# Long cross attention: the output product, the addition of the kept rows and the store done once for a pair of batches

## The chip, the cores and the metric

The kernel runs on one core of a Trainium2 chip. Its engines are TensorE (PE, with the weight loads shown apart as PEld), VectorE (DVE), ScalarE (ACT), GpSimd (POOL) and the DMA queue of SyncE (SP). The metric is the time of one execution in microseconds (us), as the median of several runs. Beside them there is one execution recorded by the profiler, from which all rows come.

## The reference

Two blocks, each of a cross attention, a self attention or state-space layer, and a mixture of experts. All work on x of 32 batches x 64 positions x 128 features. The change lies in the second block's cross attention, over a context of 1601 keys for each batch:

```
x = x + _L1_xattn_ref(_layernorm(x), ctx_1024, ctx_1024, Wq, bq, Wk, bk, Wv, bv, Wo, bo)

q = (x @ Wq.T + bq) / sqrt(8);  k = ctx @ Wk.T + bk;  v = ctx @ Wv.T + bv      # 16 heads of 8
out = softmax(q @ k.T) @ v                                                      # per batch and head
return out @ Wo.T + bo
```

What follows it is a self attention over the 64 positions (names attn_...), which reads this result, x_after, in tiles of 128 rows, two batches each.

## The kernel before, in words

`cross_attention_phase` handles one batch after another (32 batches of 64 queries). Batches 2 to 29 are in a hardware loop that has an even and an odd batch in its body; 0, 1, 30 and 31 stand outside it. Each engine goes through a written list of steps (`PE_ORDER`, `ACT_ORDER`, `DVE_ORDER`), the same for every batch. `steps` leaves out of a list what a batch doesn't have: batch 0 has nothing of a batch before it to finish (`finish=False`), and batch 31 prepares no next one (`prep=False`).

While batch b is attended, the keys, values and row maxima of batch b + 1 are prepared, and batch b - 1 is finished. The steps on TensorE are, by their letters:

- K, V (lines 2204, 2208): keys and values of batch b + 1, products of the context with the weights.
- A (line 2220), 32 of them: a first pass of the scores of batch b + 1, from which VectorE takes row maxima (line 2099); after the last one VectorE takes the negated maximum over all parts (line 2103).
- M (line 2225): these maxima are turned by TensorE, and VectorE spreads them into the queries of the next batch (line 2111).
- S (line 2243), 26 of them: the scores of batch b, for whose exponentials ScalarE is called (line 2009).
- P (line 2258), 13 of them with eight products each: exponentials times values, with 32 weight columns.
- D (line 2265): the denominators of batch b - 1. VectorE inverts them (line 2118) and multiplies (line 2120) into `o_n`.
- O (line 2270): the output product of batch b - 1, four matmuls with 64 weight columns; each appears as two records in the trace, as all matmuls on 32-bit floats here. VectorE adds the kept rows of x (step y, line 2129) into `y`, and SP stores 64 rows (line 1788).

The end of a batch in the list of TensorE reads `... S23 V3 A31 O0 S24 S25 M0 P8 P9 P10 P11 P12`. A, K, V, D, O and M share a ring of four PSUM banks by their place in the list, and `wait_for_slot` makes each wait for the reader of what was last in its bank. Tensor `y` has two halves, one for the even and one for the odd batch; the PSUM output goes to partitions 0 to 63 or 64 to 127 in the same way.

SP's queue is in order. For a batch it loads the context of batch b + 2, copies the keys of batch b + 1 in two halves (line 1847), and then stores batch b - 1, for which it waits until `out_ready` counts it. Behind batch 31's share stand the next phase's loads (lines 307 and 279), which first wait for `space_free`, that is, for the first scores of batch 31.

Of the kernel before, what the change touches and what calls it, by code (L numbers as in the profile page):

```python
# [16 lines left out]
P = 128  # L17
# [1567 lines left out]
def cross_attention_phase(nc, block, retired, side, before, dr, name, *, x_in, out):  # L1585
# [45 lines left out]
    with ExitStack() as st:  # L1631
# [44 lines left out]
        o_bias = sb("o_bias", [P, P])  # L1676
# [11 lines left out]
        o_n = sb("o_n", [P, 2 * Q])  # L1688
        y = sb("y", [P, P])
# [75 lines left out]
        stored = [sem(f"stored{n}") for n in range(2)]  # L1765
# [13 lines left out]
        def steps(order, prep, finish):  # L1779
# [5 lines left out]
        def store(sp, b, par):  # L1785
            sp.wait_ge(out_ready, b + 1)
            sp.sem_inc(wait_carried, 1)
            sp.dma_start(ov[b] if isinstance(b, int) else ov[bass.ds(b, 1)].rearrange("a q d -> (a q) d"),
                         y[par * S:(par + 1) * S]).then_inc(stored[par], 16)

        def rows_stored(sp, n):
            for par in range(2):
                sp.wait_ge(stored[par], 16 * n)

        def finish_stores(sp):
            store(sp, B - 1, 1)
            rows_stored(sp, TILES)
# [9 lines left out]
        def _(sp):  # L1807
# [45 lines left out]
            def batch(b, par, prep, finish):  # L1853
# [5 lines left out]
                if finish:  # L1859
                    store(sp, b - 1, 1 - par)  # L1860
# [109 lines left out]
        def _(act):  # L1970
# [79 lines left out]
            def batch(b, par, prep, finish):  # L2050
                for kind, u in steps(ACT_STEPS, prep, finish):
# [13 lines left out]
        def _(dve):  # L2065
# [50 lines left out]
            def normalise(b, src):  # L2116
# [3 lines left out]
                nc.vector.tensor_tensor(o_n[:], o_sb[:], r_sb[:], ALU.mult).then_inc(o_normed, 1)  # L2120

            def finish_out(b, par, src):
                dve.wait_ge(out_in_psum, b + 1)
                if not (isinstance(b, int) and b < 2):

                    dve.wait_ge(stored[par], (b - par) * 8)
                half = slice(par * S, (par + 1) * S)
                tile = x_res[half, b // 2] if isinstance(b, int) else x_res[half, bass.ds(tile_of(b, par), 1)].rearrange("p a d -> p (a d)")
# [4 lines left out]
            def tile_of(b, par):  # L2133
                return pair[0] if par == 0 else pair[0] - 1
# [8 lines left out]
            def batch(b, par, prep, finish):  # L2143
                for kind, u in steps(DVE_STEPS, prep, finish):
# [6 lines left out]
                    if kind == "r":  # L2151
                        normalise(b - 1, slot("D"))
                    if kind == "y":
                        finish_out(b - 1, 1 - par, slot("O"))
# [11 lines left out]
            normalise(B - 1, ring[:, 0])  # L2166
            finish_out(B - 1, 1, ring[:, 1])

        @block.tensor
        def _(pe):  # L2170
            def released(kind, n, u):
# [10 lines left out]
                if kind == "O":  # L2182
                    pe.wait_ge(out_ready, n + 1)

            def wait_for_slot(kind, u, b, prep, finish):

                at = RING.index((kind, u))
                there = {s for s in steps(PE_STEPS, prep, finish)}
                same = [m for m in range(len(RING)) if m % SLOTS == at % SLOTS]
                here = [m for m in same if m < at and RING[m] in there]  # L2190
                if here:
                    k, v = RING[here[-1]]
                    released(k, b - 1 if k in "DO" else b + 1, v)
                elif not (isinstance(b, int) and b == 0):
                    k, v = RING[same[-1]]
                    if k in "DO" and isinstance(b, int) and b == 1:
                        k, v = RING[[m for m in same if RING[m][0] not in "DO"][-1]]
# [310 lines left out]
```

## Time and profile before

| | us |
|---|---|
| runs, median of 3 | 1671.7 (1666.22 to 1672.33) |
| profiled execution | 1669.47 |
| its span, first to last instruction | 1667.7 |
| busy: PE / PEld | 1564.3 / 1255.3 |
| busy: DVE / ACT / POOL | 1131.3 / 966.8 / 598.7 |

The span is the recorded part of the profiled execution. Busy times overlap between engines, so the engine whose busy time fills a stage is the one to look at, and gaps in it are looked up in the list of waits. The mean granted clock of TensorE was 0.972 of its full speed. The long cross attention fills the stretch from about 446 to 1296 us.

### The profile page before, as it was taken

The page shows a single profiled execution, that of the slowest core. Times are in us where ns is not written, and L with a number is a line of the kernel's source. Part 1 is how long each engine was busy: PE and PEld are TensorE (multiplying, and loading weights), DVE is VectorE, ACT ScalarE, POOL GpSimd, SP SyncE. Part 2 cuts the span into 40 slices and gives each one's busy share as a digit, 9 for nine tenths or more (in the row PEclk, how much of TensorE's full clock was granted, in tenths as well). Part 3 has the DMA queues.
Part 4 walks back from the last instruction along what each step waited for, and adds up shares of the span by engine and source line. Part 5 has one row for each costly group of instructions (what it writes and reads, how often), then busy time and mean ns, then how long its engine had stood idle before and what let it go on. Part 6 is the DMA issues. An engine that isn't in the chain of part 4 may idle for free.

```text
span 1667.7 us, 47402 instructions
## 1 busy us (share of the span) xinstructions
PE 1564.3 (94%) x16995; PEld 1255.3 (75%) x17010; DVE 1131.3 (68%) x2700; ACT 966.8 (58%) x1894; POOL 598.7 (36%) x611
## 2 busy tenths in 40 slices
PE   7989678998899999999999999999999898899998
PEld 5655565776488888888888888888887676676676
DVE  5666475565677877778777777877774776786444
ACT  4545354333577777777767777776776233454432
POOL 3431463114444343534434343342531433442000
PEclk9989898998899999999999999999999899998999
DMA  2120112004354545445454544545443101012000
GB/s 47 33 74 1 45 39 92 20 24 110 78 128 126 128 127 132 116 122 132 122 126 126 129 121 122 132 122 131 117 110 73 29 21 47 17 31 98 19 20 18
DMA packets 101457, 137.82 MB, mean 83 GB/s; under 512 B 26808, under 2 KB 71097, under 8 KB 100854
## 3 DMA queue, kind: packets, MB, share of 16 engines
q1 hardware_dynamic: 100356, 136.10, 31.6%
q8 instruction: 60, 0.98, 0.3%
q10 hardware_dynamic: 1010, 0.48, 0.1%
q14 instruction: 31, 0.25, 0.1%
HBM read 46.97 MB, written 10.49 MB: 34 GB/s over the span
## 4 chain that ended last, share of the span: by engine, by line
PE 87%; DVE 7%; ACT 2%; issue 1%; DMA 1%; SPq 1%; POOL 0%; POOLq 0%; DVEq 0%; ACTq 0%
PE xattn_ps_b L2243 13%; PE xattn_ring L2220 12%; PE xattn_ps_o L2258 12%; PE xattn_ring L2208 5%; PE xattn_ring L2204 5%; PE ffn1m_y_ps L1114 4%; PE ffn0m_y_ps L1114 4%; PE ffn1m_hid_ps L1104 3%; PE ffn0m_hid_ps L1104 3%; PE xattn_ring L2270 2%; DVE attn_nmax L575 1%; PE ffn1a_ps L724 1%; PE xattn_ps L724 1%; PE attn_ps L724 1%; PE ssm_pj L1481 1%
## 5 line engine op out<-in xcount | busy, mean ns | idle before, releaser
L2099 DVE TENSOR_REDUCE xattn_part_max<-xattn_ring 128x1 f32<-128x400 f32 (+1 forms) x1024 | 518.2, 567 | 171.3 <-PE xattn_ring L2220 163.3
L2009 ACT ACTIVATE xattn_expo<-xattn_ps_b 128x512 f32<-128x512 f32 (+1 forms) x832 | 442.8, 603 | 105.7 <-PE xattn_ps_b L2243 102.3
L2243 PE MATMUL xattn_ps_b<-xattn_q_block,xattn_k_block 104*128 104x256 f32 (+1 forms) x1664 | 343.6, 301 | 2.3 <-DVE xattn_q_block L2111 1.5
L2220 PE MATMUL xattn_ring<-xattn_k_hi,xattn_q_bd_r 128*128 128x400 f32 (+1 forms) x1024 | 320.9, 374 | 3.1 <-DVE xattn_part_max L2099 3.1
L2243 PEld LDWEIGHTS xattn_ps_b<-xattn_q_block,xattn_k_block 104*128 104x128 f32 (+1 forms) x1664 | 280.2, 186 | 42.2 <-issue 18.3
L1919 POOL TENSOR_TENSOR xattn_k_lo<-xattn_k_full,xattn_k_hi 128x400 fp32r<-128x400 f32 (+1 forms) x128 | 133.5, 1043 | 494.3 <-ACT xattn_k_full L1981 489.5
L2258 PE MATMUL xattn_ps_o<-xattn_expo,xattn_v 128*32 128x128 f32 x6656 | 208.3, 274 | 0.0
L2258 PEld LDWEIGHTS xattn_ps_o<-xattn_expo,xattn_v 128*32 128x32 f32 x6656 | 173.9, 110 | 26.5 <-issue 21.8
L2220 PEld LDWEIGHTS xattn_ring<-xattn_k_hi,xattn_q_bd_r 128*128 128x128 f32 x1024 | 171.1, 190 | 24.5 <-issue 15.4
L2208 PE MATMUL xattn_ring<-xattn_w_kv,xattn_c 128*128 128x128 f32 (+1 forms) x832 | 114.4, 276 | 0.0
L2208 PEld LDWEIGHTS xattn_ring<-xattn_w_kv,xattn_c 128*128 128x128 f32 (+1 forms) x832 | 105.3, 188 | 10.7 <-issue 0.9
L2204 PE MATMUL xattn_ring<-xattn_c,xattn_w_kv 128*128 128x400 f32 (+1 forms) x256 | 107.8, 502 | 0.0
L1977 ACT ACTIVATE xattn_k_hi<-xattn_ring,xattn_cols 128x400 fp32r<-128x400 f32 (+1 forms) x128 | 76.2, 595 | 46.8 <-PE xattn_ring L2204 46.4
L1993 ACT ACTIVATE xattn_v<-xattn_ring 128x512 f32<-128x512 f32 (+1 forms) x128 | 65.8, 514 | 36.4 <-PE xattn_ring L2208 34.3
L1981 ACT ACTIVATE xattn_k_full<-xattn_ring,xattn_cols 128x400 f32<-128x400 f32 (+1 forms) x128 | 75.9, 593 | 0.0
L2118 DVE RECIPROCAL xattn_r_sb<-xattn_ring 128x256 f32<-128x256 f32 x32 | 56.2, 1758 | 28.6 <-PE xattn_ring L2265 28.6
L1114 PEld LDWEIGHTS ffn1m_y_ps<-ffn1m_w,ffn1m_hid 128*128 128x128 f32 x512 | 57.9, 192 | 6.6 <-issue 5.0
L1114 PEld LDWEIGHTS ffn0m_y_ps<-ffn0m_w,ffn0m_hid 128*128 128x128 f32 x512 | 57.9, 192 | 6.3 <-issue 4.8
L1114 PE MATMUL ffn1m_y_ps<-ffn1m_w,ffn1m_hid 128*128 128x128 f32 x512 | 59.4, 276 | 3.3 <-ACT ffn1m_hid L946 3.3
L1114 PE MATMUL ffn0m_y_ps<-ffn0m_w,ffn0m_hid 128*128 128x128 f32 x512 | 59.4, 276 | 3.0 <-ACT ffn0m_hid L946 3.0
L1911 POOL TENSOR_TENSOR xattn_q_block<-xattn_q_top,xattn_block_mask 64x1024 fp32r<-64x1024 f32 x32 | 60.4, 1886 | 4.8 <-PE xattn_ps_b L2243 4.5
L1911 POOL TENSOR_TENSOR xattn_q_block<-xattn_q_rest,xattn_block_mask 32x1024 fp32r<-32x1024 f32 x32 | 60.4, 1887 | 1.9
(435 smaller groups left out, 2561.2 us busy)
## 6 DMA issues: line engine op xcount, KB each, us to landing
xattn_k_block<-xattn_k_hi SPq DMA_DIRECT2D x256, 100.1 KB, 2.2
xattn_k_block<-xattn_k_hi SPq DMA_DIRECT2D x256, 100.0 KB, 2.2
xattn_c<-ctxT SPq DMA_DIRECT2D x31, 800.5 KB, 4.0
xattn_k_block<-xattn_k_lo SPq DMA_DIRECT2D x128, 100.1 KB, 2.2
xattn_k_block<-xattn_k_lo SPq DMA_DIRECT2D x128, 100.0 KB, 2.2
ffn0m_w<-moe_w SPq DMA_DIRECT2D x2, 1024.0 KB, 7.1
ffn1m_w<-moe_w SPq DMA_DIRECT2D x2, 1024.0 KB, 7.8
xattn_x<-x SPq DMA_DIRECT2D x16, 64.0 KB, 2.1
```

Source lines behind the costliest of these rows:

```text
L1104: nc.tensor.matmul(hid_ps[:, n % HB], w1_s[:, n], hT[:], start=True, stop=True).then_inc(hid_in_psum, 1)
L1114: m = nc.tensor.matmul(yf[:, e * P:(e + 1) * P], hid[:, n, t * P:(t + 1) * P], w2_s[:, n], start=k == 0, stop=k == BE - 1, skip_group_chec ...
L1911: return nc.gpsimd.tensor_tensor(dst[rows].rearrange("p (k h q) -> p k h q", k=BLOCKS, h=hb), src.unsqueeze(2).broadcast_to([n, BLOCKS, hb ...
L1919: nc.gpsimd.tensor_tensor(k_lo[:, a:a + w], k_full[:, c % 2, 0:w], k_hi[:, a:a + w].bitcast(F32), ALU.subtract).then_inc(k_lo_ready, 1)
L1977: nc.scalar.activation(k_hi[:, a:a + w], src[:, 0:w], ACT.Identity, bias=col("L1_xattn_bk")).then_inc(k_ready, 1)
L2009: nc.scalar.activation(expo[n % EXPOS][0:kn, half * 512:half * 512 + 512], ps_b[0:kn, h % SCORES], ACT.Exp).then_inc(exp_ready, 1)
L2099: nc.vector.tensor_reduce(part_max[:, j, c:c + 1], src[:, 0:CK[c][1]], AX.X, ALU.max).then_inc(first_max, 1)
L2204: nc.tensor.matmul(dst[:, 0:w], w_kv[:, 0], c_t[par][:, a:a + w], start=True, stop=True).then_inc(k_in_psum, 1)
L2208: m = nc.tensor.matmul(dst[0:kn, t * P:(t + 1) * P], c_t[par][:, k0:k0 + kn], w_kv[:, 1], start=True, stop=True, skip_group_check=True)
L2220: nc.tensor.matmul(dst[:, 0:w], q_bd_r[par][:, j * Q:(j + 1) * Q], k_hi[:, a:a + w], start=True, stop=True).then_inc(first_in_psum, 1)
L2243: m = nc.tensor.matmul(ps_b[0:kn, h % SCORES, blk % 2 * BC:(blk % 2 + 1) * BC], k_block[par][:, blk, k0:k0 + kn], q_block[par][:, blk * BC ...
L2258: m = nc.tensor.matmul(ps_o[g * VW:(g + 1) * VW, s2 * Q:(s2 + 1) * Q], v_t[par][0:kn, n, j], expo[n % EXPOS][0:kn, j * Q:(j + 1) * Q], sta ...
```

## The change

Only even batches keep the steps O and y, and each then serves the pair of batches before it (b - 2 and b - 1); the last pair is finished behind batch 31. `o_n` gets room for both batches, and each normalising writes its half in pieces of 64. The output product is four matmuls with 128 weight columns, the addition covers 128 rows, and one store writes both batches. ScalarE's copy of the next values sum (line 2014 before) gets a wait for `o_normed` of the batch before. The counts in the waits follow. `y` and `o_bias` take the place of tensors that are no longer used by then.

```diff
@@
-        o_bias = sb("o_bias", [P, P])
+        o_bias = w_ot
...
-        o_n = sb("o_n", [P, 2 * Q])
-        y = sb("y", [P, P])
+        o_n = sb("o_n", [P, 4, 2, S])
+        y = bv_wide
...
-                if kind in "SPe" or (prep if kind in "AKVMkvam" else finish):
+                if kind in "SPe" or (prep if kind in "AKVMkvam" else finish and (kind not in "Oy" or par == 0)):
...
-            sp.wait_ge(out_ready, b + 1)
+            sp.wait_ge(out_ready, b)
             sp.sem_inc(wait_carried, 1)
-            sp.dma_start(ov[b] if isinstance(b, int) else ov[bass.ds(b, 1)].rearrange("a q d -> (a q) d"),
-                         y[par * S:(par + 1) * S]).then_inc(stored[par], 16)
+            sp.dma_start(ov[b - 2:b].rearrange("a q d -> (a q) d") if isinstance(b, int) else
+                         ov[bass.ds(b - 2, 2)].rearrange("a q d -> (a q) d"), y[:]).then_inc(stored, 16)
...
-                if finish:
-                    store(sp, b - 1, 1 - par)
+                if finish and par == 0:
+                    store(sp, b)
...
                 act.wait_ge(pv_done, (b + 1) * NT)
+                if not (isinstance(b, int) and b == 0):
+
+                    act.wait_ge(o_normed, b)
...
-                nc.vector.tensor_tensor(o_n[:], o_sb[:], r_sb[:], ALU.mult).then_inc(o_normed, 1)
+                nc.vector.tensor_tensor(o_n[:, :, par], o_sb[:].rearrange("p (k q) -> p k q", k=4),
+                                        r_sb[:].rearrange("p (k q) -> p k q", k=4), ALU.mult).then_inc(o_normed, 1)
...
-                nc.vector.tensor_tensor(y[half], src[half, 0:P], tile, ALU.add).then_inc(out_ready, 1)
+                nc.vector.tensor_tensor(y[:], src[:, 0:P], tile, ALU.add).then_inc(out_ready, 2)
...
                 for k in range(4):
-                    m = nc.tensor.matmul(dst[par * S:(par + 1) * S, 0:P], o_n[:, k * S:(k + 1) * S], w_o[:, k // 2, k % 2],
-                                         start=k == 0, stop=k == 3, skip_group_check=True)
-                m.then_inc(out_in_psum, 1)
+                    m = nc.tensor.matmul(dst[:, 0:P], o_n[:, k].rearrange("p b q -> p (b q)"), w_o[:, k // 2, k % 2],
+                                         start=k == 0, stop=k == 3)
+                m.then_inc(out_in_psum, 2)
```

The order of TensorE's instructions at the end of an odd batch in the loop, before. The first row is A31; `xattn_w_o,xattn_o_n` is the output product, `xattn_ident,xattn_neg_max` the turn of the maxima.

```order
L2220 MATMUL xattn_ring<-xattn_k_hi,xattn_q_bd_r 128x402
L2173 REGISTER_ALU
L2270 MATMUL xattn_ring<-xattn_w_o,xattn_o_n 64x128 x4
L2238 REGISTER_ALU
L2243 MATMUL xattn_ps_b<-xattn_q_block,xattn_k_block 65x256 x2
L2238 REGISTER_ALU
L2243 MATMUL xattn_ps_b<-xattn_q_block,xattn_k_block 65x256 x2
L2173 REGISTER_ALU
L2225 MATMUL xattn_ring<-xattn_ident,xattn_neg_max 8x128
L2258 MATMUL xattn_ps_o<-xattn_expo,xattn_v 32x128 x24
```

The same place of the changed kernel, whose lines have moved by one:

```order
L2221 MATMUL xattn_ring<-xattn_k_hi,xattn_q_bd_r 128x402
L2239 REGISTER_ALU
L2244 MATMUL xattn_ps_b<-xattn_q_block,xattn_k_block 65x256 x2
L2239 REGISTER_ALU
L2244 MATMUL xattn_ps_b<-xattn_q_block,xattn_k_block 65x256 x2
L2175 REGISTER_ALU
L2226 MATMUL xattn_ring<-xattn_ident,xattn_neg_max 8x128
L2259 MATMUL xattn_ps_o<-xattn_expo,xattn_v 32x128 x24
```

The four output matmuls are gone there, and the turn of the maxima stands two pairs of score products behind A31. In an even batch they stay at their place and are wider, as the rows of the changed kernel around them show:

```order
L2221 MATMUL xattn_ring<-xattn_k_hi,xattn_q_bd_r 128x402
L2175 REGISTER_ALU
L2271 MATMUL xattn_ring<-xattn_w_o,xattn_o_n 128x128 x4
L2239 REGISTER_ALU
L2244 MATMUL xattn_ps_b<-xattn_q_block,xattn_k_block 65x256 x2
```

SP's queue at the end of the phase, before: behind the loop's branch come the keys' copies of batch 30, the stores of the two batches 29 and 30 (in one row of two), and the loads of the next phase.

```order
L1773 COMPARE_AND_BRANCH
L1847 DMA xattn_k_block<-xattn_k_hi 32x800 x8
L1847 DMA xattn_k_block<-xattn_k_lo 32x800 x4
L1847 DMA xattn_k_block<-xattn_k_hi 32x801 x8
L1847 DMA xattn_k_block<-xattn_k_lo 32x801 x4
L1788 DMA x_after<-xattn_y 64x128 x2
L302 UNCONDITIONAL_BRANCH
L307 DMA attn_ident<-ident 128x128
```

The same of the changed kernel, where the tensor of `y` is named `bv_wide`:

```order
L1773 COMPARE_AND_BRANCH
L1848 DMA xattn_k_block<-xattn_k_hi 32x800 x8
L1848 DMA xattn_k_block<-xattn_k_lo 32x800 x4
L1848 DMA xattn_k_block<-xattn_k_hi 32x801 x8
L1848 DMA xattn_k_block<-xattn_k_lo 32x801 x4
L1790 DMA x_after<-xattn_bv_wide 128x128
L302 UNCONDITIONAL_BRANCH
L307 DMA attn_ident<-ident 128x128
```

One store, that of batches 28 and 29, stands ahead of the next phase's loads instead of two.

## Rows read from the trace of the kernel before

**Rows 1.** The page's part 4, chain that ended last, by line.
```profile
PE xattn_ps_b L2243 13%; PE xattn_ring L2220 12%; PE xattn_ps_o L2258 12%; PE xattn_ring L2208 5%; PE xattn_ring L2204 5%; PE ffn1m_y_ps L1114 4%; PE ffn0m_y_ps L1114 4%; PE ffn1m_hid_ps L1104 3%; PE ffn0m_hid_ps L1104 3%; PE xattn_ring L2270 2%; DVE attn_nmax L575 1%; PE ffn1a_ps L724 1%; PE xattn_ps L724 1%; PE attn_ps L724 1%; PE ssm_pj L1481 1%
```

**Rows 2.** Busy time by stretch: length, each engine (instructions), PEclk, DMA share, GB/s.
```profile
446.00:1270.00 824.00, 820.38 (x10383) 718.66 (x10385) 619.42 (x1150) 611.01 (x1211) 334.01 (x278) 1.00 0.49 123
...
452.00:456.00 4.00, 4.00 (x17) 3.66 (x17) 0.83 (x2) 2.24 (x5) 1.90 (x3) 0.50 0.00 0
...
476.00:480.00 4.00, 3.67 (x86) 3.02 (x87) 1.30 (x2) 1.86 (x5) 0.00 (x0) 1.00 0.80 225
```

**Rows 3.** Waits, 480 to 1270 us, weight loads: engine, line, waited for, us, times, longest.
```profile
PEld xattn_ps_o L2258 <- issue: 20.9, 90, 0.3
```

**Rows 4.** Weight loads of lines 2270, 2208: ns min/median/max, starts; idle before 2270.
```profile
L2270 PEld LDWEIGHTS xattn_ring<-xattn_w_o,xattn_o_n x256: 132/137/138, 501.2 to 1294.8; 128*64 128x64 f32 x128
...
  issue: 5.8, 30
...
L2208 PEld LDWEIGHTS xattn_ring<-xattn_w_kv,xattn_c x769: 134/192/193, 479.9 to 1258.4; 128*128 128x128 f32 x178, 128*65 128x65 f32 x15
```

**Rows 5.** Timeline, end of batch 3: start us, us, engine, line, instruction, idle before.
```profile
552.65 2.06 DVE L2099 TENSOR_REDUCE xattn_part_max<-xattn_ring 128x1 f32<-128x401 f32 x4 [0.25 <-PE xattn_ring L2220]
...
553.67 0.43 PE L2220 MATMUL xattn_ring<-xattn_k_hi,xattn_q_bd_r 128*128 128x402 f32 x1
554.02 1.09 PE L2270 MATMUL xattn_ring<-xattn_w_o,xattn_o_n 128*64 128x128 f32 x8
554.74 0.19 DVE L2103 TENSOR_REDUCE xattn_neg_max<-xattn_part_max 128x8 f32<-128x32 f32 x1
555.04 0.69 PE L2243 MATMUL xattn_ps_b<-xattn_q_block,xattn_k_block 104*65 104x256 f32 x4
...
555.57 0.27 PE L2225 MATMUL xattn_ring<-xattn_ident,xattn_neg_max 128*8 128x128 f32 x1
```

**Rows 6.** Timeline, before and at the end of batch 0.
```profile
448.79 0.27 PE L2225 MATMUL xattn_ring<-xattn_ident,xattn_neg_max 128*8 128x128 f32 x1 [1.58 <-DVE xattn_neg_max L2103]
...
450.57 0.76 PE L2243 MATMUL xattn_ps_b<-xattn_q_block,xattn_k_block 104*128 104x256 f32 x2 [1.51 <-DVE xattn_q_block L2111]
...
474.83 0.43 PE L2220 MATMUL xattn_ring<-xattn_k_hi,xattn_q_bd_r 128*128 128x402 f32 x1
...
475.90 0.19 DVE L2103 TENSOR_REDUCE xattn_neg_max<-xattn_part_max 128x8 f32<-128x32 f32 x1
...
476.24 0.27 PE L2225 MATMUL xattn_ring<-xattn_ident,xattn_neg_max 128*8 128x128 f32 x1 [0.41 <-DVE xattn_neg_max L2103]
```

**Rows 7.** Timeline of PE in the middle of batch 2.
```profile
524.37 0.53 PE L2220 MATMUL xattn_ring<-xattn_k_hi,xattn_q_bd_r 128*128 128x402 f32 x2
...
524.74 0.40 PE L2243 MATMUL xattn_ps_b<-xattn_q_block,xattn_k_block 104*128 104x256 f32 x2
...
524.98 1.05 PE L2208 MATMUL xattn_ring<-xattn_w_kv,xattn_c 128*128 128x128 f32 x8
...
525.79 0.61 PE L2220 MATMUL xattn_ring<-xattn_k_hi,xattn_q_bd_r 128*128 128x402 f32 x2
...
526.24 0.63 PE L2243 MATMUL xattn_ps_b<-xattn_q_block,xattn_k_block 104*128 104x256 f32 x4
```

**Rows 8.** Timeline of batch 31 and of the join to the next phase.
```profile
1269.59 18.96 SPq L1788 DMA_DIRECT2D x_after<-xattn_y  x2
...
1283.98 3.54 ACT L2009 ACTIVATE xattn_expo<-xattn_ps_b 128x512 f32<-128x512 f32 x7 [2.33 <-PE xattn_ps_b L2243]
...
1287.56 0.68 PE L2243 MATMUL xattn_ps_b<-xattn_q_block,xattn_k_block 104*65 104x256 f32 x4
...
1288.60 0.58 SPq L307 DMA_DIRECT2D attn_ident<-ident  x1
...
1295.26 0.30 DVE L2129 TENSOR_TENSOR xattn_y<-xattn_ring,xattn_x_res 64x128 f32<-64x128 f32 x1 [1.18 <-PE xattn_ring L2270]
...
1296.07 0.65 DVE L504 BATCH_NORM_STATS2 attn_mom<-attn_x 128x6 f32<-128x128 f32 x2 [0.51 <-DMA attn_x<-x_after]
```

More of the change, by code:

```diff
@@ L1764, in cross_attention_phase @@
         out_ready = sem("out_ready")
-        stored = [sem(f"stored{n}") for n in range(2)]
+        stored = sem("stored")
         ov = out.rearrange("(b q) d -> b q d", q=S)
@@ L2050, in batch @@
             def batch(b, par, prep, finish):
-                for kind, u in steps(ACT_STEPS, prep, finish):
+                for kind, u in steps(ACT_STEPS, par, prep, finish):
                     if kind == "e":
@@ L2119, in normalise, with finish_out @@
                 dve.wait_ge(rden_ready, b + 1)
[L2120 to L2129 removed]
+                nc.vector.tensor_tensor(o_n[:, :, par], o_sb[:].rearrange("p (k q) -> p k q", k=4),
+                                        r_sb[:].rearrange("p (k q) -> p k q", k=4), ALU.mult).then_inc(o_normed, 1)
+            def finish_out(b, pair, src):
+                dve.wait_ge(out_in_psum, b)
+                if not (isinstance(b, int) and b < 4):
+                    dve.wait_ge(stored, (b - 2) * 8)
+                tile = x_res[:, pair] if isinstance(b, int) else x_res[:, bass.ds(pair, 1)].rearrange("p a d -> p (a d)")
+                nc.vector.tensor_tensor(y[:], src[:, 0:P], tile, ALU.add).then_inc(out_ready, 2)
             pair = [None]
[L2133 to L2134 removed]
             for u in range(UNITS):
@@ L2151, in batch @@
                     if kind == "r":
-                        normalise(b - 1, slot("D"))
+                        normalise(b - 1, 1 - par, slot("D"))
                     if kind == "y":
-                        finish_out(b - 1, 1 - par, slot("O"))
+                        finish_out(b, b // 2 - 1 if isinstance(b, int) else pair[0] - 1, slot("O"))
             batch(0, 0, prep=True, finish=False)
@@ L2165, in _ @@
             batch(B - 1, 1, prep=False, finish=True)
-            normalise(B - 1, ring[:, 0])
-            finish_out(B - 1, 1, ring[:, 1])
+            normalise(B - 1, 1, ring[:, 0])
+            finish_out(B, B // 2 - 1, ring[:, 1])
         @block.tensor
@@ L2192, in wait_for_slot @@
                     k, v = RING[here[-1]]
-                    released(k, b - 1 if k in "DO" else b + 1, v)
+                    released(k, b if k == "O" else b - 1 if k == "D" else b + 1, v)
                 elif not (isinstance(b, int) and b == 0):
-                    k, v = RING[same[-1]]
-                    if k in "DO" and isinstance(b, int) and b == 1:
-                        k, v = RING[[m for m in same if RING[m][0] not in "DO"][-1]]
-                    released(k, b - 2 if k in "DO" else b, v)
+                    there = set(steps(PE_STEPS, 1 - par, True, not (isinstance(b, int) and b == 1)))
+                    k, v = RING[[m for m in same if RING[m] in there][-1]]
+                    released(k, b - 1 if k == "O" else b - 2 if k == "D" else b, v)
             def keys(n, par, c, dst):
@@ L2362, in batch @@
                     if kind == "O":
-                        project(b - 1, 1 - par, slot("O"))
+                        project(b, slot("O"))
             over_batches(pe, batch)
```

30 lines of the change are left out of this document (15 added, 15 removed).

## The prediction

> **What bounds the kernel now.** I read the chain of work that ended last first. Lines 2243, 2220, 2258, 2208 and 2204, all TensorE work of the long cross attention, lead it, and the changed line 2270 holds 2% of it [rows 1]. So the question is what TensorE does in that stage. The busy time by stretch answers it: over 446 to 1270 us, TensorE is busy 820.38 of 824.00 us, at a granted clock of 1.00, while VectorE has 619.42 and ScalarE 611.01 [rows 2]. A batch takes 26.4 us there. The list of waits then shows no wait of TensorE for another engine between 480 and 1270 us; what its weight loads have is short idle time called "issue" in front of line 2258 (90 times, 20.9 us) [rows 3] and in front of line 2270 (30 times, 5.8 us, so 0.19 us each) [rows 4]. The reader should see two things: what is taken off TensorE shortens the stage, until another engine is late; and small gaps of TensorE repeat at fixed places.
>
> **Where the gaps are.** They stand where the width of the weight operand changes between the full array and a part of it: in front of the 64-column product (554.02 after 553.67: 0.35 us, where the step from a first-pass product to a score product in mid-batch takes 0.18, half of the 0.37 from 524.37 to 524.74), behind it, and in front of the 32-column line 2258 [rows 4, 5, 7]. By the Trainium skill, "TensorEngine Tiling (Array Packing)", section "Key Properties", a change of the tiling mode drains TensorE; the gaps agree with it. By that rule the full-width product should have no gap on either side.
>
> **Even batches (15 of them, 2 to 30).** Four matmuls stay four matmuls (eight records), and become 128 columns wide. Before: from the last first-pass product at 553.67 to the score product at 555.04 is 1.37 us [rows 5] (even batches show the same 1.37). After: 0.18 for the step out of the first pass, and eight records of full width. The nearest rows are the eight of line 2208, with the same 128x128 shape: from 524.98 to 526.24 is 1.26, less 0.37 for the two first-pass products behind them, is 0.89 [rows 7]. Sum 1.07, a gain of 0.30 us, 15 x 0.30 = 4.5. Bounds: 0.37, if the products run at the 0.81 that separates 524.98 from 525.79 and come to 0.99 with the 0.18; and a loss of 0.44, if no gap goes and the wider load shows in full: 192 against 137 ns a load [rows 4], 0.055 x 8. I take 0.30, because in those rows the 128-column loads are hidden. A rule speaks against that. The Trainium skill, "TensorE: Matmul & The Clock Gate", section "LDWEIGHTS (loading the stationary operand)", says that a load's time goes by its columns over 1.2 GHz. An estimate from that page for 64 more columns is 53 ns a load, 0.43 us for the eight records, 6.4 us over 15 batches; by it the sum below would be 13.0 - 6.4 = 6.6 if nothing hid the loads.
>
> **Odd batches (1 to 29, 15 of them).** The whole step goes, but not its whole time, since a wait appears behind it. Behind the product stand two pairs of score products and then the turn of the maxima (line 2225), which needs VectorE's negated maximum (line 2103), and that needs the last four row maxima. These run from 552.65 to 554.71, one behind the other, started by TensorE work that stands ahead of the product and so doesn't move [rows 5]. Batch 0 shows the end of a batch without the product: from the start of line 2103 at 475.90 to line 2225 at 476.24 is 0.34 us, TensorE idle 0.41 in front of it, and the whole stretch from the last first-pass product at 474.83 to line 2225 takes 1.41 [rows 6]. Batch 3 takes 553.67 to 555.57 = 1.90 for it [rows 5]. So 0.49 us is gained in each odd batch and not 1.37. 15 x 0.49 = 7.35. The maximum alone gives the same: 554.74 + 0.34 = 555.08, against 555.57 now, so the lower bound is near the value, 0.4. The upper one is 1.19, the 1.37 less 0.18 of the step that stays, if the wait weren't there. I take 0.49, since batch 0 is this very order of work. TensorE would idle from 553.67 + 0.18 + 0.53 (555.04 to 555.57) = 554.38 to 555.08, 0.7 us. In even batches line 2225 would come 0.30 earlier, 555.27, still behind the 555.08 of the maximum, so no wait there.
>
> **Batch 31** makes no keys for a next batch, so line 2225 isn't in it. Without the product, the score products wait for the exponentials: seven run from 1283.98 in 3.54 us, so the sixth ends at about 1287.0, and the last pair of score products starts at 1287.1. It stands at 1287.8 now, 0.24 behind 1287.56 [rows 7, 8]. Gain 0.65; the bounds are 0.4, if an exponential ends that much later than an even share of the seven says, and 1.19.
>
> **The queue of SP.** In batch 31 the store of line 1788 waits for the added rows, and the two stores stand in one row from 1269.59 for 18.96 us; the next phase's weights and x are queued behind it and start at 1288.60 [rows 8]. The changed order has no store in batch 31. The loads then follow batch 30's store and wait only until batch 31 has begun, some 16 us sooner. What that is worth is read at the join: VectorE ends its last addition at 1295.26 + 0.30 and waits 0.51 us for x before the next phase's statistics at 1296.07 [rows 8]. After this the last addition itself is late, so 0.45 is gained, bounds 0 and 1.0.
>
> **Edits at nothing.** Of 32 additions of 64 rows 16 go and 16 get 128 rows; VectorE idles behind PE there, as in 0.25 in front of the last four maxima [rows 5]. The write into o_n in pieces of 64 has the same element count; it would have to lengthen by more than that 0.25 to reach the maxima. Its new wait on ScalarE in front of the copy (o_normed of the batch before) was met a batch earlier: the copy stands at a batch's start and the product of the batch before came after the normalising. The wait of the next batch's first value product for the output's ring slot goes too, but TensorE idles for no other engine there [rows 3]. The last product keeps its place behind the normalising.
>
> **Sum.** 4.5 + 7.35 + 0.65 + 0.45 = 12.95, 13 us. The profiled execution took 1669.5 (span 1667.7), so 1656.5; the median of the runs shown is 1671.7, 2.2 higher, which gives 1658.7, and their lowest is 1666.2. I name 1657.5, between the two. A measurement of this kernel can tell about 0.5%, 8.4 us, from no change.
>
> **Rivals.**
> 1. The even product gets no cheaper: the gaps stay (gain 7.35 + 0.65 + 0.45 = 8.45, 1662), or the wider loads show as well (15 x 0.44 = 6.6 less, 1.85 gained, 1668). For it: the 0.19 in front could come from the product's own semaphores. Against: it is long behind too; 554.02 to 555.04 is 1.02 for eight records that take 0.89 in line 2208's rows, which no wait on o_n explains [rows 5, 7]. 16%.
> 2. No new wait in odd batches: 15 x 1.19 = 17.85 + 4.5 + 1.1 = 23.4, 1646. It needs the row maxima 0.7 us earlier, or the turn of the maxima later in the order. Against: batch 0 waited. 5%.
> 3. Slower. The new wait of 0.7 us in each odd batch makes the clock fall. After the two waits of 1.58 and 1.51 us near 449 the granted clock was 0.50 over 452 to 456; after batch 0's 0.41 it stayed at 1.00 over 476 to 480 [rows 2, 6]. If it fell for 4 us at half speed, it would cost 2 us fifteen times, 30, less 13 gained: 17 slower, 1674.5 from the profiled time. It turns slower from 0.9 us a batch. 4%.
> 4. The change doesn't move what it says, for instance the stall hides another 0.3 us of the odd gain and the join gives nothing: 8 us gained, 1662. 5%.
> The forecast itself gets 70%, with its own range 1652 to 1663.
>
> **How the numbers follow.** Nearly all of the forecast and rival 2 lie over 0.5% faster; half of rivals 1 and 4 does: 0.66 + 0.05 + 0.07 = 0.78. Same: 0.17. Slower over 0.5%: rival 3 and mishap, 0.05. The range goes from 1649 (the ends of the terms, and 2 us of the runs' spread) to 1666 (rivals 1 and 4).
>
> **What would show it.** Line 2270's successor has 128 records instead of 256, 15 groups in the stage, without idle "issue" time in front of or behind them; line 2225 waits for line 2103 some 0.4 to 0.7 us in each odd batch; odd batches take 25.9 us and even ones 26.1, a pair 52.0 instead of 52.8; the granted clock stays 1.00; the next phase's loads start near 1270 and VectorE no longer waits for x at the join. A pair at 51.4 or less would say that the new wait isn't there, one at 52.3 that the even product got no cheaper, and a clock under 1.00 in the stage would make the prediction wrong in sign.

## The result, and the profile after the change

The changed kernel takes 1656.37 us (median of 4 runs, 1653.57 to 1658.02); the kernel before takes 1672.01 in the 4 runs beside it. The ratio is 0.9917, with a 95% interval of 0.9897 to 0.9936. A second set of runs gave 1658.1 us and 0.9922 (0.9907 to 0.9937). So the change gains 0.8%, some 13 to 14 us. The profiled execution took 1658.02 us, where 1656.5 had been worked out for it.

TensorE's busy time fell by 17.5 us, from 1564.3 to 1546.8:

```profile
span 1656.2 us, 47057 instructions
...
PE 1546.8 (93%) x16867; PEld 1244.1 (75%) x16882; DVE 1126.8 (68%) x2684; ACT 967.6 (58%) x1894; POOL 599.0 (36%) x611
```

The busy time by stretch (columns as in [rows 2]) shows TensorE at full clock as before, but with 10.46 us without work where [rows 2] has 3.62:

```profile
446.00:1270.00 824.00, 813.54 (x10403) 715.10 (x10401) 616.35 (x1135) 619.53 (x1227) 334.72 (x284) 1.00 0.49 124
```

The waits of 480 to 1255 us name most of it. There was no wait of TensorE for another engine in this stretch before. Now the turn of the maxima waits in each odd batch, 0.42 us each; the weight load in front of it, which waits with it, has 0.65 us. The idle "issue" time in front of line 2259 falls from 90 times to 74 [rows 3]:

```profile
PEld xattn_ps_o L2259 <- issue: 17.2, 74, 0.3
...
PEld xattn_ring L2226 <- DVE xattn_part_max L2103: 9.7, 15, 0.6
...
PE xattn_ring L2226 <- DVE xattn_neg_max L2107: 6.3, 15, 0.4
```

The gap behind the output product goes as well. It stood as idle "issue" time in front of the weight loads of the score products. The first line is before (480 to 1270 us), the second after; there are 30 places fewer, as many as the output product had in [rows 4]:

```profile
PEld xattn_ps_b L2243 <- issue: 17.4, 89, 0.3
...
PEld xattn_ps_b L2244 <- issue: 12.5, 59, 0.3
```

The two places that the prediction speaks of are the ends of a batch. The first four rows are an even batch, on PE (columns as in [rows 5]). From the last first-pass product to the score product it is 527.32 to 528.39, 1.07 us, and to the turn of the maxima 1.62. In [rows 5] the same stretches are 1.37 and 1.90:

```profile
527.32 0.43 PE L2221 MATMUL xattn_ring<-xattn_k_hi,xattn_q_bd_r 128*128 128x402 f32 x1
527.58 1.05 PE L2271 MATMUL xattn_ring<-xattn_w_o,xattn_o_n 128*128 128x128 f32 x8
528.39 0.71 PE L2244 MATMUL xattn_ps_b<-xattn_q_block,xattn_k_block 104*65 104x256 f32 x4
528.94 0.27 PE L2226 MATMUL xattn_ring<-xattn_ident,xattn_neg_max 128*8 128x128 f32 x1
...
553.43 0.43 PE L2221 MATMUL xattn_ring<-xattn_k_hi,xattn_q_bd_r 128*128 128x402 f32 x1
553.70 0.72 PE L2244 MATMUL xattn_ps_b<-xattn_q_block,xattn_k_block 104*65 104x256 f32 x4
554.84 0.27 PE L2226 MATMUL xattn_ring<-xattn_ident,xattn_neg_max 128*8 128x128 f32 x1 [0.41 <-DVE xattn_neg_max L2107]
```

The last three rows are the end of an odd batch, where the product is gone: 553.43 to 554.84 is 1.41 us, with the new wait in it. VectorE's rows of that place say why: its last four row maxima and the negated one run as before, one behind the other, and the turn starts 0.33 us after the negated maximum does:

```profile
552.41 2.06 DVE L2103 TENSOR_REDUCE xattn_part_max<-xattn_ring 128x1 f32<-128x401 f32 x4 [0.25 <-PE xattn_ring L2221]
554.51 0.19 DVE L2107 TENSOR_REDUCE xattn_neg_max<-xattn_part_max 128x8 f32<-128x32 f32 x1
```

The output product's own line no longer has idle "issue" time in front of it, against 5.8 us in 30 places in [rows 4]. Its loads take 192 ns in place of 137. What is left is the product of the last pair, which waits for the normalising:

```profile
L2271 PEld LDWEIGHTS xattn_ring<-xattn_w_o,xattn_o_n x128: 186/192/333, 527.4 to 1285.0; 128*128 128x128 f32 x128
...
  DVE xattn_o_n L2124: 5.0, 2
```

At the join, SP's loads of the next phase come far ahead of their use, and VectorE goes from the last addition to the statistics without a wait for x (compare [rows 8]). The table of attn_bias_full, the last row here, starts 1.40 us after the last addition started:

```profile
1262.44 0.35 SPq L307 DMA_DIRECT2D attn_ident<-ident  x1
...
1283.57 2.07 PE L2271 MATMUL xattn_ring<-xattn_w_o,xattn_o_n 128*128 128x128 f32 x8 [2.31 <-DVE xattn_o_n L2124]
...
1285.74 0.29 DVE L2134 TENSOR_TENSOR xattn_bv_wide<-xattn_ring,xattn_x_res 128x128 f32<-128x128 f32 x1 [2.22 <-PE xattn_ring L2271]
1285.94 0.48 DVE L504 BATCH_NORM_STATS2 attn_mom<-attn_x 128x6 f32<-128x128 f32 x2
...
1287.14 1.19 DVE L492 TENSOR_TENSOR attn_bias_full<-attn_dist,attn_slopes 128x1024 f32<-128x1024 f32 x1
```

In the tables below, a batch is counted from one turn of the maxima to the next, and a pair is the median over the pairs of the loop. "Stage" is from the turn at the end of batch 0 to that at the end of batch 30. "Batch 31" is from there to the last denominator product, and "join" from there to the start of attn_bias_full. Each comes from the starts of single instructions in the trace. The two kernels were profiled three times each (the further ones are experiments 9 to 11 and 8):

| us | before, three profiles | after, three profiles | gained, means |
|---|---|---|---|
| start of the execution to the turn of batch 0 | 476.2, 477.7, 473.2 | 476.9, 479.2, 478.7 | -2.6 |
| stage | 792.99, 792.91, 792.84 | 782.17, 781.63, 781.90 | 11.0 |
| a pair | 52.87, 52.87, 52.87 | 52.17, 52.11, 52.13 | 0.73 |
| batch 31 | 22.22, 22.22, 22.22 | 21.85, 21.81, 21.58 | 0.47 |
| join | 6.26, 7.31, 6.40 | 6.26, 6.26, 5.35 | 0.70 |

The parts that the change touches gain 12.2 us. The work ahead of them ends anywhere in a range of 6 us; three profiles each are too few to say whether the 2.6 us of the first row are chance.

### The profile page after: what moved, and what is told of

Same layout as the page of the kernel before. It is cut to its first block, busy times and chain, and to the rows that moved or that the text cites. A ratio compares the mean times of both kernels' runs of the same rounds, so it can differ in the third digit from the quotient of the medians.

```text
span 1656.2 us, 47057 instructions
## 1 busy us (share of the span) xinstructions
PE 1546.8 (93%) x16867; PEld 1244.1 (75%) x16882; DVE 1126.8 (68%) x2684; ACT 967.6 (58%) x1894; POOL 599.0 (36%) x611
## 4 chain that ended last, share of the span: by engine, by line
PE 84%; DVE 9%; ACT 2%; issue 2%; SPq 1%; DMA 1%; POOL 0%; POOLq 0%; DVEq 0%; ACTq 0%
PE xattn_ps_o L2259 12%; PE xattn_ps_b L2244 12%; PE xattn_ring L2221 12%; PE xattn_ring L2209 5%; PE xattn_ring L2205 5%; PE ffn1m_y_ps L1114 4%; PE ffn0m_y_ps L1114 4%; PE ffn0m_hid_ps L1104 3%; PE ffn1m_hid_ps L1104 3%; DVE xattn_part_max L2103 2%; DVE attn_nmax L575 1%; PE attn_ps L724 1%; PE ffn1a_ps L724 1%; PE xattn_ps L724 1%; PE ssm_pj L1481 1%
```

## The experiments

Lines with + and - are against the kernel before in experiment 1, and against the changed kernel in all others. The ratio is to the kernel before.

### 1. The wide product alone

```diff
-                    m = nc.tensor.matmul(dst[par * S:(par + 1) * S, 0:P], o_n[:, k * S:(k + 1) * S], w_o[:, k // 2, k % 2],
-                                         start=k == 0, stop=k == 3, skip_group_check=True)
+                    m = nc.tensor.matmul(dst[:, 0:P], o_n[:, k].rearrange("p b q -> p (b q)"), w_o[:, k // 2, k % 2],
+                                         start=k == 0, stop=k == 3)
```

The kernel before with 128 columns in every batch: it keeps 32 products, additions and stores. Half of each product is of no use, and `o_n` is zeroed once at the start.

> The kernel before, with one part of the change alone: every batch still has its output product, addition and store, but the product's weight operand is 128 columns wide (both halves of o_n; the half of the other batch is not used). Theory (the width change costs time on both sides of the product): each of the 30 batches in the stage gets 0.28 us shorter, from the last first-pass product to the score product behind 1.07 instead of 1.37, the issue idle in front of the product is gone; 8 to 9 us faster than the kernel before, ratio 0.995. Rival (the gaps are the product's own waits, and the wider loads show): no faster, or up to 13 us slower, with 1.37 us or more over the same stretch.

Measured: 1663.62 us, ratio 0.9955 (0.993 to 0.998). Stage 784.53, 8.4 us shorter than in the kernel before; pair 52.30. Each batch ends as an even one of the changed kernel does, and the odd one of the same place as in [rows 5] reads:

```profile
555.62 0.43 PE L2224 MATMUL xattn_ring<-xattn_k_hi,xattn_q_bd_r 128*128 128x402 f32 x1
555.89 1.05 PE L2274 MATMUL xattn_ring<-xattn_w_o,xattn_o_n 128*128 128x128 f32 x8
556.70 0.71 PE L2247 MATMUL xattn_ps_b<-xattn_q_block,xattn_k_block 104*65 104x256 f32 x4
557.25 0.27 PE L2229 MATMUL xattn_ring<-xattn_ident,xattn_neg_max 128*8 128x128 f32 x1
```

What follows: a product that computes twice as much is 0.285 us quicker in its place. Widening every product gives 0.57 of the 0.71 to 0.76 us that a pair gains in the changed kernel; in the stage it is the larger part of the change, and it needs no pair. The idle "issue" time in front of the product is gone, and that in front of the score products stands at 60 places in 480 to 1255 us, as in the changed kernel (59).

### 2. The last row maxima made short

```diff
-                nc.vector.tensor_reduce(part_max[:, j, c:c + 1], src[:, 0:CK[c][1]], AX.X, ALU.max).then_inc(first_max, 1)
+                nc.vector.tensor_reduce(part_max[:, j, c:c + 1], src[:, 0:16 if u >= 28 else CK[c][1]], AX.X, ALU.max).then_inc(first_max, 1)
```

The last four maxima of a batch read 16 columns instead of 400, so VectorE ends sooner; that part of the maximum is left out.

> The changed kernel, but the last four row maxima of a batch read 16 columns instead of 400 (it leaves out the rest of the last key chunk in the maxima). Theory (odd batches now wait for VectorE's maxima in front of the turn): the wait of 0.7 us goes, a pair takes 51.5 us instead of 52.17, even batches stay; 10 us faster than the changed kernel, about 1646. Rival (TensorE's own issue or another wait takes the same place): under 2 us faster than the changed kernel.

Measured: 1651.95 us, ratio 0.9901 (0.9881 to 0.9921). Stage 776.66, 5.5 us shorter than in the changed kernel and not 10; even batches stay at 26.2, odd ones go from 25.94 to 25.51. The end of an odd batch, on PE:

```profile
549.88 0.43 PE L2221 MATMUL xattn_ring<-xattn_k_hi,xattn_q_bd_r 128*128 128x402 f32 x1
550.15 0.73 PE L2244 MATMUL xattn_ps_b<-xattn_q_block,xattn_k_block 104*65 104x256 f32 x4
550.89 0.27 PE L2226 MATMUL xattn_ring<-xattn_ident,xattn_neg_max 128*8 128x128 f32 x1
```

What follows: the wait of the odd batch is the row maxima's, as predicted, and it is worth 0.40 us a batch (1.41 less 1.01), not the 0.7 that the prediction gave. The turn still doesn't follow the last score record at the 0.12 us of an even batch, but 0.29 behind it: the negated maximum started at 550.56, and 0.33 us later comes the turn, as in the changed kernel. Short maxima can't go below that chain from the last first-pass product to the turn.

### 3 and 6. When the next phase's loads start

```diff
             over_batches(sp, batch)
+            sp.wait_ge(second_in_psum, B * NH - 1)
```

SP waits for nearly all scores of batch 31 before the next phase's loads. In experiment 6 it is `sp.wait_ge(pv_done, (B - 1) * NT + 9)`, a value product late in batch 31.

> The changed kernel with one wait more: SyncE's queue waits, ahead of the next phase's loads, for the last scores of batch 31, so that the loads start as late as in the kernel before. Theory (earlier loads shorten the join to the next phase): from the end of the last addition to the ALiBi product of VectorE (line 492) takes about 2.1 us again instead of 1.1, and VectorE waits for x; 1.0 us by the trace of the changed kernel, 0.45 by the prediction. Rival (loads were hidden anyway): the stretch stays at 1.1.

> As e3_sp_waits, with a later wait, since there the loads still started 10 us ahead of the last addition where the kernel before had 6.7: SyncE's queue waits for the eighth matmul of the ninth value step of batch 31. Theory (late loads lengthen the join): the loads start about 7 us ahead of the last addition (8 if the last product runs at the lower clock), VectorE waits for x or for the ALiBi inputs, and from the end of the last addition to line 492 takes 1.8 to 2.1 us. Rival: it stays 1.1, and the 1.0 us of the changed kernel came from elsewhere.

Measured in 3 (one run, 1661.49 us): the loads began at 1279.33, 10 us ahead of the last addition at 1289.30, and attn_bias_full came 1.40 us behind it as in the changed kernel, where they began 22 to 23 us ahead. So 10 us ahead is soon enough; loads as late as in the kernel before were not reached. Its batch 31 took 24.52 us, 2.7 to 2.9 longer than in the changed kernel, since the granted clock was 0.50 twice for 3.4 us in it. Measured in 6 (one run, 1658.58 us): the loads began 6.35 us ahead of the last addition. One wait for x is back, on VectorE:

```profile
1285.96 0.29 DVE L2135 TENSOR_TENSOR xattn_bv_wide<-xattn_ring,xattn_x_res 128x128 f32<-128x128 f32 x1 [1.31 <-PE xattn_ring L2272]
...
1287.42 0.29 DVE L504 BATCH_NORM_STATS2 attn_mom<-attn_x 128x6 f32<-128x128 f32 x1 [0.32 <-DMA attn_x<-x_after]
...
1287.85 1.19 DVE L492 TENSOR_TENSOR attn_bias_full<-attn_dist,attn_slopes 128x1024 f32<-128x1024 f32 x1
```

It takes 1.89 us from start to start (1.60 from the addition's end, under the range expected), against 1.40 in the changed kernel and 1.99 to 3.14 in the three profiles of before. So late loads do cost time at the join, 0.5 us here. Before, they begin 6.66 us ahead of the last addition [rows 8], about as in 6, and mostly cost more. Experiment 1, which stores every batch as before, lies between: 7.51 us ahead, and 1.97 from the last addition to attn_bias_full. The distance alone doesn't set the price, and what else does stays open.

### 4. A key product in the gap

```diff
-                   A27 S20 V2 A28 A29 S21 S22 A30 S23 V3 A31 O0 S24 S25 M0 P8 P9 P10 P11 P12"""
-    ACT_ORDER = """c0 e0 k0 v0 e1 e2 e3 e4 e5 k1 e6 e7 e8 e9 e10 e11 k2 e12 e13 e14 v1 k3 e15 e16 e17 e18 e19 e20 v2 e21 e22
+                   A27 S20 V2 A28 A29 S21 S22 A30 S23 V3 A31 O0 S24 S25 J0 M0 P8 P9 P10 P11 P12"""
+    ACT_ORDER = """j0 c0 e0 k0 v0 e1 e2 e3 e4 e5 k1 e6 e7 e8 e9 e10 e11 k2 e12 e13 e14 v1 k3 e15 e16 e17 e18 e19 e20 v2 e21 e22
```

J0 is the first key product of the batch that follows, taken out of the start of an even batch and put into the gap of the odd one; the counts of the waits follow.

> The changed kernel, with work put where TensorE waits: the first key product of the batch after next moves from the start of an even batch to the end of the odd batch before it, in front of the turn of the maxima (its PSUM bank swapped with that of the first value product), and ScalarE takes it out at the start of the even batch, in front of its copy. Theory (0.7 us of idle TensorE in odd batches): the odd batch grows by at most 0.1 us and the even one shrinks by 0.65, a pair 51.6 instead of 52.17, 8 to 9 us faster than the changed kernel, about 1648. Rival (the key product was itself the cover for ScalarE's work on its result): the first-pass products of the even batch wait, and less than 3 us is gained.

Measured: 1651.32 us (5 runs, 1645.76 to 1653.62), ratio 0.9879 (0.9859 to 0.9898); it beats both kernels. Stage 772.76, pair 51.51: even batches fall from 26.23 to 25.52, odd ones grow from 25.94 to 25.99. PE at the end of an odd batch:

```profile
556.51 0.43 PE L2236 MATMUL xattn_ring<-xattn_k_hi,xattn_q_bd_r 128*128 128x402 f32 x1
556.78 0.72 PE L2259 MATMUL xattn_ps_b<-xattn_q_block,xattn_k_block 104*65 104x256 f32 x4
557.34 0.84 PE L2220 MATMUL xattn_ring<-xattn_c,xattn_w_kv 128*128 128x400 f32 x2
558.02 0.27 PE L2241 MATMUL xattn_ring<-xattn_ident,xattn_neg_max 128*8 128x128 f32 x1
```

What follows: the key product takes 0.68 us there (557.34 to 558.02), and the odd batch grows by only 0.06. So about 0.6 us at that place was free, 0.71 is taken off the even batch, and the pair gains 0.65 (0.60 and 0.62 against the changed kernel's other two profiles). This is the direct measure of what the removed product of an odd batch left unused.

### 5. The maxima asked for sooner

```diff
-                   A27 S20 V2 A28 A29 S21 S22 A30 S23 V3 A31 O0 S24 S25 M0 P8 P9 P10 P11 P12"""
+                   A27 S20 A28 A29 V2 S21 S22 A30 A31 S23 V3 O0 S24 S25 M0 P8 P9 P10 P11 P12"""
```

> The changed kernel with another order at the end of each batch: the last four first-pass products stand ahead of the value product V2 and of S23 and V3, so that VectorE can start its last four maxima sooner. Theory (the turn of the maxima waits for a chain of four maxima on VectorE, which idles 0.25 us ahead of them): odd batches get 0.2 to 0.25 us shorter, even ones stay, 3 to 4 us faster than the changed kernel. Rival (the last first-pass product sets it, not the chain): it stands 0.4 us sooner and odd batches get 0.4 shorter, 6 us. A third (the second score pair waits for ScalarE's exponential and holds the turn as well): under 0.1 us a batch.

Measured: 1667.28 us, ratio 0.9978 (0.9966 to 0.9989), which is 9 us slower than the changed kernel: the expectation was wrong in sign. Stage 789.96; even batches 26.6, odd ones 26.09, both longer. Its waits show it, first those of 480 to 1255 us, then the timeline of an odd batch's end:

```profile
PEld xattn_ring L2209 <- DVE xattn_part_max L2103: 8.6, 29, 0.3
PEld xattn_ps_b L2244 <- ACT xattn_expo L2010: 4.6, 16, 0.3
...
551.00 4.42 DVE L2103 TENSOR_REDUCE xattn_part_max<-xattn_ring 128x1 f32<-128x400 f32 x9
...
555.90 1.06 DVE L2103 TENSOR_REDUCE xattn_part_max<-xattn_ring 128x1 f32<-128x401 f32 x2 [0.48 <-PE xattn_ring L2221]
556.99 0.19 DVE L2107 TENSOR_REDUCE xattn_neg_max<-xattn_part_max 128x8 f32<-128x32 f32 x1
...
557.32 0.27 PE L2226 MATMUL xattn_ring<-xattn_ident,xattn_neg_max 128*8 128x128 f32 x1
```

What follows: the ring's banks go by the place in the list. VectorE is still at nine maxima in a row when value product V2 (line 2209) wants the bank of one of them, so TensorE waits 0.3 us in every batch, in the even ones too. A30 and A31 are then late, VectorE idles 0.48 us for them, and the last maxima end no sooner relative to the turn: the turn comes 0.33 us after the start of the negated maximum again. A step moved ahead also moved the reader of a bank that another step needed. The score products' wait for exponentials (16 times) is a second cost of the closer packing. Of the 9 us, the stage has 8; the rest is in batch 31 (23.12 us), where the granted clock was 0.50 for 3.4 us.

### 7. The pair without the width

```diff
-                for k in range(4):
-                    m = nc.tensor.matmul(dst[:, 0:P], o_n[:, k].rearrange("p b q -> p (b q)"), w_o[:, k // 2, k % 2],
-                                         start=k == 0, stop=k == 3)
+                for half in range(2):
+                    for k in range(4):
+                        m = nc.tensor.matmul(dst[half * S:(half + 1) * S, 0:P], o_n[:, k, half], w_o[:, k // 2, k % 2],
+                                             start=k == 0, stop=k == 3, skip_group_check=True)
```

One product a pair, but as two halves of 64 columns; addition, store and order are those of the changed kernel.

> The changed kernel, but in an even batch the pair's output product is made in two halves of 64 columns, eight matmuls instead of four: the pairing alone, without the wider operand. Theory (all of the change's gain beside the join comes from width and from fewer matmuls, and an odd batch gains only 0.49): from the last first-pass product to the turn of the maxima 2.77 us in even batches (1.90 before and 0.87 for eight more records) and 1.41 in odd ones; a pair takes 53.25 against 52.87 before, and the whole is 5 to 6 us slower than the kernel before, less 1 for the join: ratio 1.003. Rival (odd batches gain the whole step of 1.37): a pair 52.4, ratio 0.996.

Measured: 1673.78 us, ratio 1.0019 (1.0006 to 1.0031), near the 1.003 expected. Stage 793.18, pair 52.89 and not 53.25: nothing is left of the gain, but the pairing costs less than expected, since an even batch's end takes 2.38 us (581.62 to 584.00) and not 2.77. An even batch's end, on PE:

```profile
581.62 0.43 PE L2221 MATMUL xattn_ring<-xattn_k_hi,xattn_q_bd_r 128*128 128x402 f32 x1
581.98 1.58 PE L2272 MATMUL xattn_ring<-xattn_w_o,xattn_o_n 128*64 128x128 f32 x16
583.49 0.68 PE L2244 MATMUL xattn_ps_b<-xattn_q_block,xattn_k_block 104*65 104x256 f32 x4
584.00 0.28 PE L2226 MATMUL xattn_ring<-xattn_ident,xattn_neg_max 128*8 128x128 f32 x1
```

What follows: the even batch takes 26.96 us, 0.48 more than before, and the odd one 25.93, 0.46 less (with the same wait of 0.42 us). Moving work from an odd batch to an even one is worth nothing by itself: what the odd batch saves beside its new wait, the even one pays for the eight more records. They cost it 0.48 us and not the 0.87 of eight steps of 0.109, because the two halves overlap in part (last section). The idle time in front of the product is back too (2.7 us in 14 places).

### 8 to 11. Both kernels again

> The changed kernel as it is, timed again beside the others on the same chip. Every theory expects a ratio of 0.991 to 0.993 to the kernel before, a pair of 52.17 us in the stage, and the stage's start to differ by some us from run to run. Open is the last output product: if it runs at the lower clock here too (1.65 us for its eight starts instead of 0.82), the clock's fall ahead of it is usual and the kernel before was the exception.

> The kernel before, unchanged. Question: the last output product took 0.815 us for its eight starts at full granted clock before, and 1.65 us at half clock in the changed kernel. If the fall of the clock belongs to the change (theory 1: the earlier loads and the shorter ring leave TensorE with another recent history), this run shows 0.8 us again. If it is chance where the fall comes (theory 2), it may show 1.65 us here too. The stage starts anywhere from 448 to 453 us by both.

> The kernel before, unchanged, a second time, for the same question: theory 1 expects 0.8 us for the eight starts of the last output product in both runs; theory 2 expects 1.65 us in one of them at least, with a granted clock of 0.50 there.

> The changed kernel, unchanged, on the same question: theory 1 expects 1.65 us for the eight starts of the last output product; theory 2 allows either. The pair of batches takes 52.1 to 52.2 us by both.

The changed kernel again (8): 1658.1 us, ratio 0.9922 (0.9907 to 0.9937). The single profiles 9, 10 and 11 took 1670.96, 1665.84 and 1658.44. They were for one question: in the changed kernel's first profile the last output product ran at half clock, its eight starts in 1.65 us, and in the kernel before at full clock, in 0.82. In the further profiles of before they took 1.02 and 1.26, and in those of the changed kernel 1.65 and 0.88. The granted clock fell 0.6 and 0.3 us behind the product's start in 9 and 10 and 1.9 us behind it in 11; in 8 it fell 1.3 us ahead of it. Busy time by stretch (columns as in [rows 2]) of the microsecond behind the product's start, first of 10, with a mean clock of 0.62, then of 11, with 1.00:

```profile
1291.00:1292.00 1.00, 1.00 (x7) 1.00 (x8) 0.00 (x0) 0.00 (x0) 0.00 (x0) 0.62 0.75 205
```

```profile
1285.00:1286.00 1.00, 1.00 (x8) 0.81 (x8) 0.00 (x0) 0.00 (x0) 0.00 (x0) 1.00 0.00 0
```

What follows: theory 1 (the fall belongs to the change) falls. TensorE does the same before it in both kernels: it idles 0.6 us, does the denominators and idles 2.31. Whether the fall comes before, in or after the product differs from run to run, and it moves the end by up to 0.8 us.

## Why the prediction was right, step by step

**What bounds the stage, and the gaps.** Right. The work taken off TensorE shortened the stage, and the clock stayed at 1.00 through it, so rival 3 didn't occur. That the gaps belong to the narrow operand is shown by experiments 1 and 7: they go when only the width changes, and they stay when everything but the width changes. By the Trainium skill, "TensorEngine Tiling (Array Packing)", section "Key Properties", a change of tiling mode drains TensorE; the runs agree, and put the price here at 0.285 us for one 64-column product among full-width ones.

**Even batches, 0.30 us.** Right in the sum, with two terms off against each other. The stretch from A31 to the scores is the 1.07 that was worked out, but as 0.27 + 0.81 and not as 0.18 + 0.89. The 0.18 was read at the wrong place. In both traces the first-pass products directly behind a value product (A19, A28, A31) take 0.27 to a first-pass, score or full-width record behind them. Those between score products take 0.18 to 0.19, alone (A4, A10, A25, A30) or in pairs, and so does the place that the prediction read. The product itself ran at the 0.81 that had been the bound. The period of an even batch fell by 0.26 to 0.28 (26.49 to 26.2). Rival 1 had two halves: that the gaps stay, and that the wider loads show. Both are shown wrong by experiment 1. The loads did lengthen by 55 ns, near the 53 ns estimated from the Trainium skill, "TensorE: Matmul & The Clock Gate", section "LDWEIGHTS (loading the stationary operand)". Only this difference agrees: for the whole load that rule gives 53 and 107 ns, and the trace has 137 and 192. But the longer loads lay behind the products: the single starts are 0.108 to 0.112 us apart at 128 columns and 0.109 at 64.

**Odd batches, 0.49 us.** Right: A31 to the turn takes 1.41 us as batch 0 had it [rows 6], and the wait comes 15 times. The period fell by 0.45 (26.385 to 25.94; 0.46 and 0.48 in the other two profiles). The size of the idle time was off. The prediction had 0.7 us; the profile names 0.41 for TensorE, and by the cadence of an even batch (0.12 us from the last score record to the turn) it is 0.57, since the turn stands 0.69 behind that record at 554.15. The step out of A31 is again 0.27 and not 0.18, and the four score records take a little longer than in an even batch. What can be used of it is between 0.40 (experiment 2) and about 0.6 (experiment 4). Rival 2, with 1.19 us in each odd batch, was wrong as a case, and too high as a ceiling: even with short maxima the batch gained 0.89 (1.90 less 1.01).

**The stage as a sum.** 4.5 + 7.35 = 11.85 had been given; 10.8, 11.3 and 10.9 were measured, profile against profile in the table's order. So 0.06 us a pair is missing at the mean, and 0.07 in the first profile. Of this, 0.02 is the end of the even batch: from A31 to the turn it gained 0.28 and not 0.30, since the first score record behind a wide product takes 0.20 us to the next one, and 0.17 behind a narrow one. The rest lies in the first 12 us of the batches. There A11 stands later behind the turn than before, by 0.02 us in even batches and 0.045 in odd ones in the first profile, and by 0.005 and 0.01 in experiment 8; in both traces that distance then stays up to A31. What delays it, and differently in each profile, stays open.

**Batch 31, 0.65 us.** 0.64 in one of three profiles (22.22 to 21.58), 0.37 and 0.41 in the others. Those two have a wait that the prediction didn't have, in front of batch 31's first scores, which now are reached sooner than the keys have been copied; the row of the first profile of after, on PE:

```profile
1261.93 0.95 PE L2244 MATMUL xattn_ps_b<-xattn_q_block,xattn_k_block 104*128 104x256 f32 x6 [0.31 <-DMA xattn_k_block<-xattn_k_lo]
```

Experiment 11 has no such row. The step was right, and the price of a transfer that had been just hidden was left out.

**The join, 0.45 us.** The mechanism was right, the size too low. From the start of the last addition to attn_bias_full it took 2.45, 3.14 and 1.99 before and 1.40, three times, after: 1.1 us gained at the mean. The term counted only the 0.51 us of the wait in front of the first statistics; in the trace of before there is more between the statistics and the next row, where loads of x still landed (1296.97 and 1297.26), and in experiment 9 a second wait of 0.56. Against it stands the clock's fall at the last product, up to 0.8 us in either direction, so that batch 31's last denominators to attn_bias_full gained 0, 1.05 and 1.05 in the table's order, 0.70 for the means.

**Edits at nothing.** Right as far as it shows: no wait for the copy of ScalarE, for the addition or for the normalising's three-dimensional write is in the lists, and VectorE's maxima stand at the same distances.

**The total.** 12.95 had been given for the parts that the change touches, 12.2 was measured as the mean of three profiles each. The profiled executions differ by 1669.47 - 1658.02 = 11.45 and the medians by 15.6 and 12.6 (the second from 1670.66 in the second set of runs). In the first pair of profiles the stage starts 0.6 us later in the changed kernel; how far such a shift makes up the rest of the spread can't be read without a trace of each run. That the named 1657.5 came within about 1 us of the measured medians is closer than this spread lets any forecast be, and so in part luck: the stage gave 0.85 us less than its terms, batch 31 0.2 less and the join 0.25 more. Rival 4, with 8 us, fell as well, since the odd batches did gain 0.45 us or more; only its half on the join held, in the first pair of profiles.

## What to carry to other kernels

Before pairing work to fill a wider operand, try the wider operand alone: here it gave at least three quarters of what a pair of batches gained in the stage (0.45% of the whole time, where the full change gave 0.8%), with an operand half of which is of no use, while the pair without the width gave none. When work is taken away in front of a step that another engine feeds, read how late that engine is there from a place that already lacks the work (batch 0 here), and put other work into what is left: a key product moved into the gap gave another 0.4%. When steps are moved in a list that also sets who shares a buffer, look first at which reader the moved step then depends on.

## What was not expected of the hardware

- Two halves of the narrow product partly run beside each other. In experiment 7 the sixteen records start within 1.31 us (581.98 to 583.29), with steps of 0.052 to 0.058 us in the middle, where the two halves write different partitions; the eight of the kernel before are 0.109 apart.
- A product of 64 columns pays at three places: 0.36 us from A31 instead of 0.27, 0.16 instead of 0.11 behind its first record, and 0.20 instead of 0.03 from its last record to the scores, of which the next step gives 0.03 back. The scores with 65 columns pay nothing of the kind: from A31 to them it is 0.27 us in the changed kernel's odd batches, as to the 128-column product in the even ones.
- TensorE's granted clock fell to 0.50 at the end of the stage in each of these profiles, but anywhere between 1.3 us ahead of the last product's start and 1.9 us behind it in one and the same kernel, with the same idle time in front. In experiments 3, 5 and 7 it was also 0.50 for one or two stretches of 3.4 us within batch 31, which took 24.52, 23.12 and 23.17 us, where the changed kernel took 21.58 to 21.85. Between the turns at the ends of batch 0 and batch 30 it was 1.00 in every profile.
- The stage starts between 447.9 and 453.0 us over these profiles, with nearly the same code ahead of it. A gain of a few us is therefore best read from a stretch that both kernels share, and not from the total.
